# DLRM interaction tower on one core: a looped kernel with four to six tables picked by products against a straight-line one with eight

**Profile.** One profiled execution on the slowest core, in us unless ns is written; L12 is line 12 of the kernel. 1 busy time (PEld: TensorE's weight loads), 2 busy tenths in 40 slices (PEclk: granted clock), 3 DMA queues, 4 the chain that ended last, 5 costly groups with the idle time before them and its releaser, 6 DMA issues.

```text
span 146.0 us, 4619 instructions
## 1 busy us (share of the span) xinstructions
PE 116.7 (80%) x1923; PEld 106.5 (73%) x1923; DVE 71.6 (49%) x226; ACT 39.9 (27%) x129; POOL 86.8 (59%) x91
## 2 busy tenths in 40 slices
PE   2909593566939999999889957997999995488994
PEld 2809592565928989998678947985899993385992
DVE  0299920000465799578705606762889115219101
ACT  0000022000630926431515430070274305028011
POOL 4589877772005777777777777777877777500000
PEclk9995569975555999999999996899999999857999
DMA  2844444445998432222222112221111222200000
GB/s 53 163 153 151 152 150 162 167 161 166 271 245 234 161 94 60 55 58 58 54 53 54 52 44 52 54 54 54 54 51 48 54 58 61 54 0 4 0 4 1
DMA packets 6426, 13.04 MB, mean 89 GB/s; under 512 B 2410, under 2 KB 2535, under 8 KB 6410
## 3 DMA queue, kind: packets, MB, share of 16 engines
q1 hardware_dynamic: 3592, 6.91, 15.9%
q0 software_dynamic: 2688, 5.51, 14.5%
q10 hardware_dynamic: 130, 0.38, 0.9%
HBM read 12.80 MB, written 0.00 MB: 88 GB/s over the span
## 4 chain that ended last, share of the span: by engine, by line
POOL 38%; DMA 20%; issue 16%; PE 9%; SPq 9%; DVE 5%; POOLq 1%; ACT 1%; DVEq 0%
POOL rows L283 38%; DMA pid_i<-picked_ids 16%; SPq L248 8%; DMA rows<-table,idx_now 3%; PE p_mlp L645 2%; DVE z L236 2%; PE p_et L750 2%; PE p_mlp L750 1%; PE p_et L607 1%; PE p_pick L750 1%; DVE onehot L326 1%; POOLq L69 1%; DVE res L334 1%; PE p_gram L738 1%; ACT pid L447 0%
## 5 line engine op out<-in xcount | busy, mean ns | idle before, releaser
L283 POOL DMA_INDIRECT rows<-table,idx_now x84 | 85.3, 1015 | 39.0 <-issue 24.7
L326 DVE TENSOR_SCALAR onehot<-pid,prow 125x128 bf16 (+1 forms) x96 | 16.6, 273 | 19.4 <-ACT pid L447 19.4
L607 PE MATMUL p_et<-ident,rows 128*128 128x128 f32 x84 | 17.3, 304 | 10.9 <-DMA rows<-table,idx_now 8.4
L638 PE MATMUL p_mlp<-z,w1z_sb 128*128 128x128 f32 x168 | 22.3, 288 | 0.0
L607 PEld LDWEIGHTS p_et<-ident,rows 128*128 128x128 f32 x84 | 11.1, 153 | 14.1 <-DMA rows<-table,idx_now 10.3
L638 PEld LDWEIGHTS p_mlp<-z,w1z_sb 128*128 128x128 f32 x168 | 21.2, 204 | 0.1
L225 ACT COPY z<-p_gram 27x112 f32<-27x112 f32 x56 | 13.7, 244 | 26.8 <-PE p_gram L621 20.2
L225 DVE COPY z<-p_gram 27x112 f32<-27x112 f32 x56 | 15.0, 268 | 8.5 <-PE p_gram L621 5.9
L566 PE MATMUL p_mlp<-onehot,tab 125*128 125x128 f32 x64 | 11.1, 345 | 6.7 <-DMA tab<-picked_tables 6.7
L566 PEld LDWEIGHTS p_mlp<-onehot,tab 125*128 125x128 f32 x64 | 10.1, 249 | 7.6 <-DMA tab<-picked_tables 7.6
L216 DVE COPY ct<-p_et 128x384 f32<-128x384 f32 (+1 forms) x12 | 7.5, 624 | 16.4 <-PE p_et L607 16.3
(11 more groups left out here) (62 smaller groups left out, 122.5 us busy)
## 6 DMA issues: line engine op xcount, KB each, us to landing
tab<-picked_tables SPq DMA_DIRECT2D x6, 500.0 KB
w1z_sb<-w1z SPq DMA_DIRECT2D x7, 256.0 KB
rows<-table,idx_now POOLq DMA_INDIRECT x84, 2.6
pid_i<-picked_ids SPq DMA_DIRECT2D x3, 250.0 KB
w_sb<-w SPq DMA_DIRECT2D x1, 512.0 KB
pid<-picked_ids ACTq DMA_DIRECT2D x1, 375.0 KB
x_rows<-x SPq DMA_DIRECT2D x1, 256.0 KB, 9.7
w1x_sb<-w1x SPq DMA_DIRECT2D x1, 256.0 KB
```

The source lines that it names most:

```text
L283: pool.indirect_dma_start(out=rows[:, slot, :], out_offset=None, in_=table, in_offset=bass.IndirectOffsetOnAxis(ap=idx_now[:, u, g:g + 1], ...
L326: last = nc.vector.tensor_scalar(onehot[k][:, c, :], ids_now, prow[:, c:c + 1], None, ALU.is_equal)
L607: last = nc.tensor.transpose(p_et[tile % ET_BANKS][:, k * P:(k + 1) * P], rows[:, slot, :], ident[:])
L638: last = nc.tensor.matmul(p_h1[n], w1z_sb[:, g, n * P:(n + 1) * P], z[:, g, :], start=False, stop=(g == JB - 1))
```

**Starting point.**

- time, median of 3 runs (lowest to highest): 147.71 us (147.69 to 148.32)
- span of the profiled execution, first to last instruction (its own time stands nowhere else): 146.0 us
- TensorE busy: 116.7 us (80%)
- GpSimd busy (84 gathers): 86.8 us (59%)
- VectorE busy: 71.6 us (49%)
- ScalarE busy: 39.9 us (27%)
- bytes moved by DMA: 13.04 MB
- mean granted TensorE clock, share of full speed: 0.871

**Task.**

```python
# B = 512 samples, F = 26 tables of 1000 to 125000 rows x 128 float32
e = jnp.stack([tbl_0[ids[:, 0]], ..., tbl_25[ids[:, 25]]], axis=1)      # 512 x 26 x 128
c = jnp.concatenate([e, r_dense_x[:, None, :]], axis=1)                 # 512 x 27 x 128
z = jnp.einsum('bfd,bgd->bfg', c, c)[:, triu_i, triu_j]                 # 351 pairs
h = jnp.concatenate([z, r_dense_x], axis=1)                             # 512 x 479
h = jnp.maximum(h @ W_top1 + b_top1, 0.0)                               # 479 -> 512
h = jnp.maximum(h @ W_top2 + b_top2, 0.0)                               # 512 -> 256
y = h @ W_top3                                                          # 256 -> 1
```

**Patch.** The loops are gone: every turn is written out. Eight tables are picked once for all 512 samples, and 18 are gathered, 128 samples of one table at a time, straight from each table with ids as they were loaded. A table is split into a float32r copy (`hi`, by ScalarE) and the rest (`lo`, by VectorE), and both are multiplied by a float32r one-hot of 512 columns. ScalarE copies the ids into PSUM, where VectorE compares them with seven of a partition's eight row numbers; ScalarE makes the eighth by absolute value and relu. The dense features lie in rows of `z` that were padding, so layer 1 takes 7 products a block instead of 8. Gram products of a turn stand between layer products of the turn before. In the last turn columns 0 to 19 of the gram and the first five of seven layer-1 products come before the last two banks of gathered rows, and the other columns and products after them. The program before stands above; of it only the lines that have direct counterparts are shown as removed.

```diff
-PICKED = [5, 6, 11, 12]
-PICKED_ENDS = [16, 17]
-GATHERED = PICKED_ENDS + [f for f in range(F) if f not in PICKED_ALL]
-VECTORS = GATHERED + [F] + PICKED
+PICKED = [5, 6, 11, 12, 16, 17, 18, 19]
+GATHERED = [f for f in range(F) if f not in PICKED]
+VECTORS = [F] + PICKED + GATHERED
...
+BANK_ROWS = [range(0, 4), range(4, 8), range(8, 10), range(10, 14), range(14, 18)]
+BANKS = len(BANK_ROWS)
+DVE_BANKS = [(1, 3), (2, 1), (2, 3), (3, 1), (3, 3)]
+ACT_BANKS = [(t, b) for t in range(TURNS) for b in range(BANKS) if (t, b) not in DVE_BANKS]
+GW = 28
+JB = GW // QUADS
+SPARE = QP - NF
...
-        tab = [sb(f"tab{k}", [PICK_P, PICK_K, D]) for k in range(len(PICKED_ALL))]
-        onehot = [sb(f"onehot{k}", [PICK_P, PICK_K, TILE_B], bf16) for k in range(len(PICKED_ALL))]
+        idx_sb = sb("idx_sb", [P, TURNS * G], i32)
+        rows = sb("rows", [P, 2 * G, D])
+        prow = sb("prow", [P, 2 * PICK_K])
+        pid = [sb(f"pid{k}", [P, B], i32) for k in range(PIDS)]
+        tab = [sb(f"tab{k}", [P, PICK_K, D]) for k in range(TABS)]
+        hi = [sb(f"hi{k}", [P, PICK_K, D], fp32r) for k in range(2)]
+        lo = [sb(f"lo{k}", [P, PICK_K, D], fp32r) for k in range(2)]
+        onehot = [sb(f"onehot{k}", [P, PICK_K, B], fp32r) for k in range(2)]
+        ct = sb("ct", [P, B, GW])
+        z = sb("z", [P, JB, B])
...
+        p_et = [pb(f"p_et{k}", [P, 4, TILE_B]) for k in range(2)]
+        p_gram = [pb(f"p_gram{u}", [P, 512]) for u in range(UNITS)]
+        p_ab = pb("p_ab", [P, 2, B])
+        p_cd = pb("p_cd", [P, 2, B])
+        p_pair = [p_ab, p_cd]
+        p_products = [p_gram[u][:, 0:CLASS_B * GW].rearrange("p (b g) -> p b g", g=GW) for u in range(UNITS)]
+        p_warm = p_cd[:, 1, 0:P]
+        p_h2 = [p_cd[:, n, 0:TILE_B] for n in range(N2)]
+        p_y = p_cd[0:1, 0, TILE_B:2 * TILE_B]
+        last_h1 = [p_ab[:, 0, 0:TILE_B], p_ab[:, 1, 0:TILE_B], p_cd[:, 0, 0:TILE_B], p_cd[:, 1, 0:TILE_B]]
+        last_h2 = [p_et[n][:, 0, :] for n in range(N2)]
+        last_y = p_et[0][0:1, 1, :]
...
+        def copy_bank(engine, copy, finished, t, b):
+            n = t * BANKS + b
+            fs = BANK_ROWS[b]
+            engine.wait_ge(s_et, n + 1)
+            copy(ct[:, samples(t), FIRST_ROW + fs[0]:FIRST_ROW + fs[0] + len(fs)],
+                 p_et[n % 2][:, 0:len(fs), :].rearrange("p f s -> p s f")).then_inc(finished, 1)
+        def z_blocks(copy, t, u, classes, f1, j0, j1):
+            for s in classes:
+                products = p_products[u].rearrange("p b (k j) -> p j k b", j=QUADS)
+                for j in range(QUADS):
+                    b0 = t * TILE_B + u * UNIT_B + s * CLASS_B
+                    last = copy(z[QP * j:QP * j + f1, j0:j1, b0:b0 + CLASS_B],
+                                products[QP * s:QP * s + f1, j, j0:j1, :])
+            return last
+        @block.sync
+        def _(sp):
+            sp.dma_start(idx_sb[:, 0:G], idx[:, 0:G]).then_inc(s_idx[0], 16)
+            sp.dma_start(pid[0][:], pick_ids[0:1, :].broadcast_to([P, B])).then_inc(s_pid[0], 16)
+            sp.dma_start(prow[:], pick_rows).then_inc(s_prow, 16)
+            sp.dma_start(tab[0][:], pick_tables[0]).then_inc(s_tab[0], 16)
+            sp.dma_start(idx_sb[:, G:], idx[:, G:]).then_inc(s_idx[1], 16)
+            for k in range(1, NP):
+                if k >= PIDS:
+                    sp.wait_ge(s_onehot, 2 * (k - PIDS) + 2)
+                    sp.wait_ge(s_onehot_act, k - PIDS + 1)
+                sp.dma_start(pid[k % PIDS][:], pick_ids[k:k + 1, :].broadcast_to([P, B])).then_inc(s_pid[k], 16)
+                if k >= TABS:
+                    sp.wait_ge(s_lo, k - TABS + 1)
+                sp.dma_start(tab[k % TABS][:], pick_tables[k]).then_inc(s_tab[k], 16)
+                if k == 1:
+                    sp.dma_start(xt_sb[:], xt).then_inc(s_xt, 16)
+            for j in range(QUADS):
+                sp.dma_start(z[QP * j + NF:QP * (j + 1), :, :], xz[j]).then_inc(s_xz, 16)
+            for j in range(QUADS):
+                sp.dma_start(z[QP * j + NE:QP * j + NF, 0:JE, samples(LAST)], none).then_inc(s_xz, 16)
+            sp.dma_start(w1_sb[:], w1).then_inc(s_w, 16)
+            sp.dma_start(w2_sb[:], w2).then_inc(s_w, 16)
+            sp.dma_start(w3_sb[:], w3).then_inc(s_w, 16)
+            sp.dma_start(b1_sb[:], b1).then_inc(s_w, 16)
+            sp.dma_start(b2_sb[:], b2).then_inc(s_w, 16)
+            sp.wait_ge(s_y, TURNS)
+            sp.dma_start(out, y_sb[:]).then_inc(s_out, 16)
+            sp.wait_ge(s_out, 16)
...
-            with pool.Fori(1, LAST) as i:
-                for u in range(UNITS):
...
+            nc.gpsimd.memset(ct[:, :, 0:1], 0.0).then_inc(s_pad, 1)
+            for t in range(TURNS):
+                if t < 2:
+                    pool.wait_ge(s_idx[t], 16)
+                for b in range(BANKS):
+                    n = t * BANKS + b
+                    if t >= 2:
+                        pool.wait_ge(s_et, n - 2 * BANKS + 1)
+                    for g in BANK_ROWS[b]:
+                        pool.indirect_dma_start(
+                            out=rows[:, (t % 2) * G + g, :], out_offset=None, in_=tables[g],
+                            in_offset=bass.IndirectOffsetOnAxis(ap=idx_sb[:, t * G + g:t * G + g + 1], axis=0),
+                        ).then_inc(s_row[n], 16)
...
+            def one_hot(k):
+                dve.wait_ge(s_psum_id, k + 1)
+                if k >= 2:
+                    dve.wait_ge(s_pick, k - 1)
+                for c0, c1 in ((0, 4), (4, ACT_K)):
+                    nc.vector.tensor_tensor(
+                        onehot[k % 2][:, c0:c1, :],
+                        p_gram[k % 2][:].rearrange("p (a b) -> p a b", a=1).broadcast_to([P, c1 - c0, B]),
+                        prow[:, c0:c1].rearrange("p (c a) -> p c a", a=1).broadcast_to([P, c1 - c0, B]),
+                        ALU.is_equal).then_inc(s_onehot, 1)
+            def rest(k):
+                dve.wait_ge(s_hi, k + 1)
+                nc.vector.tensor_tensor(lo[k % 2][:], tab[k % TABS][:], hi[k % 2][:].bitcast(fp32), ALU.subtract)\
+                    .then_inc(s_lo, 1)
...
+            def early_products(u):
+                dve.wait_ge(s_gram[u], TURNS)
+                z_blocks(nc.vector.tensor_copy, LAST, u, range(0, QUADS, 2), NE, 0, JE).then_inc(s_z_dve[u], 1)
+            def late_products(u):
+                dve.wait_ge(s_late_gram[u], 1)
+                z_blocks(nc.vector.tensor_copy, LAST, u, range(0, QUADS, 2), NF, JE, JB).then_inc(s_late_z_dve[u], 1)
...
+            dve.wait_ge(s_prow, 16)
+            for k in range(NP):
+                one_hot(k)
+                rest(k)
+            dve.wait_ge(s_w, 16 * 5)
+            products(0, 0)
...
+            def ids(k):
+                act.wait_ge(s_pid[k], 16)
+                if k >= 2:
+                    act.wait_ge(s_onehot, 2 * (k - 2) + 2)
+                nc.scalar.copy(p_gram[k % 2][:], pid[k % PIDS][:]).then_inc(s_psum_id, 1)
+            def high(k):
+                act.wait_ge(s_tab[k], 16)
+                if k >= 2:
+                    act.wait_ge(s_pick, k - 1)
+                nc.scalar.copy(hi[k % 2][:], tab[k % TABS][:]).then_inc(s_hi, 1)
+            def one_hot(k):
+                if k > 0:
+                    act.wait_ge(s_onehot_act, k)
+                nc.scalar.activation(gap[:], pid[k % PIDS][:], ACT.Abs, bias=prow[:, PICK_K + ACT_K:PICK_K + ACT_K + 1])\
+                    .then_inc(s_gap, 1)
+                act.wait_ge(s_gap, k + 1)
+                nc.scalar.activation(onehot[k % 2][:, ACT_K, :], gap[:], ACT.Relu, bias=1.0, scale=-1.0)\
+                    .then_inc(s_onehot_act, 1)
+            def columns(q, s):
+                act.wait_ge(s_pick, 2 * q + 2)
+                v = FIRST_PICK + 2 * q
+                nc.scalar.copy(ct[:, s, v:v + 2], p_pair[q % 2][:, :, s].rearrange("p v s -> p s v"))\
+                    .then_inc(s_column[q], 1)
...
+            ids(0)
+            act.wait_ge(s_prow, 16)
+            one_hot(0)
+            high(0)
+            ids(1)
+            one_hot(1)
+            high(1)
+            act.wait_ge(s_xt, 16)
+            nc.scalar.copy(ct[:, :, DENSE], xt_sb[:]).then_inc(s_dense, 1)
+            for k in range(2, NP):
+                ids(k)
+                high(k)
+                one_hot(k)
+                if k % 2:
+                    columns(k // 2 - 1, slice(0, B))
+                if k == 3:
+                    bank(0, 0)
+                if k == 4:
+                    bank(0, 1)
+                    bank(0, 2)
+                if k == 5:
+                    bank(0, 3)
+                if k == 6:
+                    bank(0, 4)
+            bank(1, 0)
+            bank(1, 1)
+            bank(1, 2)
+            columns(PAIRS_OF_PICKS - 1, samples(0))
+            columns(PAIRS_OF_PICKS - 1, slice(TILE_B, B))
+            act.wait_ge(s_w, 16 * 5)
+            products(0, 0)
...
+            def pick(k):
```

(305 more changed lines are left out.)

595 lines of the change are left out of this document (128 added, 467 removed).

**Forecast.** GpSimd's gather issue bound the kernel before; after, the chain of picks and weights (about 64 us) plus three turns of copies and TensorE work (about 50 us) reaches 114 us, later than the gathers, and with the store 118 us; range 108 to 131.

**After the run.** Slower: a run takes 10.4% more time than it did.

The change makes the kernel slower: 168.64 us median (162.13 to 183.43) against 147.7 us, a ratio of 1.104 (95% interval 1.095 to 1.113). The ratio is taken over the runs of 162.13 and 162.75 us; the other two, 174.54 and 183.43 us, were granted a lower mean clock (0.79 and 0.75 against 0.87) and are left out of it. The prediction was 118 us.

What follows compares the result with a forecast made beforehand.

Steps and rivals of the forecast that it cites:

- TensorE's work behind the weights: From the weights at about 64 us, three turns of copies and TensorE work follow one another, about 50 us, to 114.
- TensorE work of 10 us a turn: TensorE's share of each of the three turns after the weights arrive, 10 us each, following that turn's copies.
- late products among 20 layer products (4 us): Last turn, after the last gathered rows: part of about 11 us of work left; 4 us for this part.
- 8 layer products (at 0.112 us): Last turn, after the late copies and before layer 2 and 3: eight products at 0.112 us, within about 11 us.
- about 50 us: Three turns of copies (8 x 0.27 us for a unit on each engine) and 10 us of TensorE work, from 64 to 114 us.
- 114 us: End of the three turns of copies and TensorE work behind the weights, later than the gathers; with the store 118 us.
- VectorE's time for a table: Pick phase: comparing seven of eight rows of 512 ids and subtracting once takes 5.3 us a table, 42 us for eight.
- first layer product, once the weights are there: Weights load last of 9.2 MB and, with waits for free buffers, are there at about 64 us; the turns start from there.
- one gather after another: GpSimd issues the 72 gathers 1.24 us apart, 89 us in all, the first at about 4 us.
- all rows landed: Last gathered rows are there at about 100 us, with 4 us allowed for slower issue while VectorE compares.
- gathers no longer bind: The chain of picks, weights and three turns ends at 114 us, later than the gathers and their work.
- The way to a slower end: Picks: float32r no faster than float32, 15 us a table, picks end near 130 us, time 175 us; chance of slower 0.06.

**Why the prediction was wrong.**

The forecast was 118 us (108 to 131), faster with a chance of 0.92. Measured were 162 us and more, 1.104 times the time before (1.095 to 1.113).

**The main cause is the spreading of gram products among layer products on TensorE.** With nothing undone but this order, gram units and layer products in blocks, the kernel took 133.0 us (130.9 to 135.3), 0.902 of the time before (0.897 to 0.906). All the rest of the change is thus a gain, about 14 us, and the mixing turns it into a loss. There are 96 gram groups, most of four or eight gram products, among layer products. A layer product and a group of four took 0.61 us at full clock, the same work in blocks 0.37 us. Over the two turns that both kernels ran at full clock, 50 groups, the mixed order took 38.8 us and the blocks 26.2 us. A group among single layer products therefore costs about 0.25 us beyond its own time; 96 of them are about 24 us. The price hangs on the size of the groups: with groups half as many and twice as large, two layer products and their group took 0.88 us where two steps had taken 1.21 us, so an alternation taken away saved 0.33 us, and one that stayed cost 0.14 us. With the gram products in blocks, a full-width transpose put behind each layer product cost only its own 0.11 us, so it is not the interruption by itself but the gram group. At a change between layer products and gram products the next weights began to load only when their product began, where with the transpose they loaded 0.11 us ahead. The Trainium skill (TensorEngine Tiling (Array Packing), Key Properties) says that a change of tiling mode, not of the tile alone, drains TensorE. About 0.25 us a group and the late weight loads fit that; no run here shows the mode or the drain as such. The small column count, the placement in a quarter of the partitions and the number of products in a group were not tried apart, so which of them costs the time stays open.

**The step that failed** is TensorE's work behind the weights. The prediction gave it "TensorE work of 10 us a turn" for three turns, 30 us, and let the last turn end with "late products among 20 layer products (4 us)". Both put the alternation at nothing. In the changed kernel TensorE was busy for 89 us behind 63 us, with the gram products in blocks for 56 us behind 64 us, for the same number of products. So 33 us of it came with the order, by the alternations and the clock that fell with them, and the rest was put too low as well (the second term, below). The trace of the kernel before held gram products only in runs of their own, a whole unit of 64 samples at a time, so its rates said nothing on the alternation. The late products took 12 us and not 4, but this alone does not show the alternation: in blocks they took 12.3 us, there with a wait and a fallen clock.

**More than half of the first turn's loss is the clock.** TensorE waited 2.8 us for copies just ahead of it, the granted clock fell to 0.50 (1.2 GHz) at 63 us and stayed there for 28 us of mixed products, so a step took 0.97 us and not 0.61. Over 28 steps this is 10 us of the 17 us by which the stretch (28 us) exceeds the same products in blocks (10.7 us). The wait alone does not explain the fall: with the gram products in blocks TensorE waited 2.9 us at the same place, and the clock stayed at 1.00. With 36 transposes of the identity in this wait the first mixed blocks ran at full clock, but in the profiled execution the clock fell later, for 27 us of mixed products. The fastest execution of that kernel, with a mean clock of 0.977, still took 153.25 us. So the clock is worth about 9 us of the 162, and the alternations, by 153.25 less 130.91 us, about 22 us; this split is an estimate, as the kernel in blocks had a mean clock of 0.947.

**A second term was mis-sized.** A float32 product shows as two records of 0.112 us (14 undivided layer products are 28 records and took 3.13 us), and the prediction took each record for a product. Its "8 layer products (at 0.112 us)" are 0.224 us each: 28 layer-1 and 8 layer-2 products a turn cost 8 us, not 4. If the 10 us a turn rest on the same rate, which the prediction does not say, this is 16 us of TensorE's work, as the layers of all four turns stand behind 64 us. That is enough for the 13 us by which the kernel with blocks (130.91 us) missed the forecast of 118 us; it is arithmetic, and no run tries it alone. The sum has a gap of its own besides: three turns, each of two units with 8 copies of 0.27 us and of 10 us on TensorE, are 43 us and not the "about 50 us" that led to 114 us.

What came out as predicted:

| step | predicted | measured in the changed kernel |
|---|---|---|
| VectorE's time for a table | 5.3 us (its rows, 3.5 x 1.22 + 1.22, make 5.5) | 2.29 + 1.75 + 1.22 = 5.26 us |
| first layer product, once the weights are there | 64 us | 63.1 us, by luck: weights and biases had landed at about 54 us |
| one gather after another | 1.24 us | 1.25 us, 72 of them, the last begun at 92.3 us |
| all rows landed | 100 us | about 96 us (3.5 us from issue to landing) |
| gathers no longer bind | yes | yes: the chain leaves GpSimd at 37 us |

The agreement on the first layer product is luck. The prediction had it wait for the weights; these were issued at 36.0 us and landed 14.0 us later, the biases were issued at 38.3 us and landed 15.4 us later. What it waited for at 63.1 us was ScalarE's copy into `z`, at the end of a chain that ran through gathered rows that took 11 us to land, the last table's picks and the first gram.

The way to a slower end that the prediction named, float32r no faster than float32 (0.95 us for 512 columns by its rows, whose 32 are again records and so 16 products), did not come: 0.23 us were measured at full clock. The time ended on that side all the same, by a step that the prediction didn't price.

**What to carry to other kernels.**

Keep TensorE's small products that go to a quarter of the partitions in one run, beside the full-width products and not among them: a group of four or eight among single layer products cost about 0.25 us beyond its own time here, as much as the layer product itself (0.22 us). Price an order that the old trace does not contain as unknown, not at the rate of runs of one kind, and count what one product is in records before dividing. Where a rewrite of many parts comes out slower, undo the order on the busiest engine first: here that alone moved the time from 162 to 133 us, part of it by the clock.

**What the hardware showed that was not expected.**

- At half clock the mixed stream did not get the full clock back for 28 us in the changed kernel (63 to 91 us) and 27 us in the one with transposes ahead of the first mixed block (112.6 to 139.7 us), although TensorE was busy throughout. In both it came back about 2 us after layer 2's undivided products had begun (0.98 from 93 to 95 us, 1.00 from 142 to 144 us). With the gram products in blocks the clock, fallen after a wait at 112 us, was at 0.79 on average again between 119 and 122 us; with groups half as many and twice as large it was back in about 6 us. Why the return takes longer in the mixed order was not isolated.
- After the same wait of 2.9 us ahead of the first layer product the clock stayed at 1.00 in the kernel with blocks (64 to 77 us). It fell to 0.50 between 66 and 69 us in the kernel that has a transpose behind each layer product besides. What decides it was not isolated.
- Gathered rows took 11 us from issue to landing (37.35 to 48.4 us) while the weights were loading and the DMA share stood at 0.96 over 36 to 50 us, against a median of 3.5 us. TensorE's picks of the last table stood behind the transposes of these rows: 4.5 us of waiting.
